# A five-layer attention kernel: norms and value copies on ScalarE, contexts transposed in place in PSUM, another order on TensorE

### What does this kernel compute?

```python
x = norm(x + attn(x, ctx, keys_masked)) * g1 + beta1      # layer 0, 16 heads of 16
x = norm(x + relu(x @ w_ff1 + b1) @ w_ff2 + b2) * g2 + beta2
x = norm(x + attn(x, ctx)) * gamma + beta                 # layer 1
x = norm(x + attn(x, x, causal)) * ln1_g + ln1_b          # layer 2, biases on q, k, v
x = norm(x + attn(x, ctx)) * ln2_g + ln2_b                # layer 3, biases on q, k, v
x = norm(x + top2_of_8_experts(x)) * ln3_g + ln3_b        # router, gelu experts
a = attn(x, ctx, window, one key head) @ Wo + bo          # layer 4
g = silu(concat(a, x) @ Wg + bg); o = a * g + x * (1 - g)
out = rms_norm(o) * rms_w; out -= mean of out over the rows
```

### What was edited?

The norm of the first stage is applied by ScalarE as `y * rstd + nb`, with `nb = -mean * rstd` formed by GpSimd from a negated mean that VectorE leaves. The values' copy out of PSUM goes to ScalarE in all slots of the first stage but those with feed-forward work; the values' biases, which come out of the softmax as a constant, are folded once into a later row of biases. `normalise` transposes the contexts within their own PSUM bank, and reads them from there. On TensorE the keys are projected in two halves, one before and one after the transposition of the rows; in the slot with the feed-forward output alone the transposed scores come ahead of the projections. In the last stage the maxima are turned over into another PSUM bank (`ps_xv`, not `ps_qk`).

```diff
-    def mt_bank(with_qk):
-
-        return ps_qk[:].bitcast(BF16)[:, 0:P] if with_qk else ps_w[:].bitcast(BF16)[:, 2 * (D + P):2 * (D + P) + P]
+
+
+    mt_bank_ff, mt_bank_light = ps_qk[:].bitcast(BF16)[:, 0:P], ps_w[:].bitcast(BF16)[:, 2 * (D + P):2 * (D + P) + P]
+    mt_bank_c = ps_xv[:].bitcast(BF16)[:, 0:P]
...
+                wait(pe, mt_sb, n["t"] - 1)
...
-        def keys(n):
+        def keys(n, halves=range(KC)):
...
-                for o in range(KC):
+                for o in halves:
...
-        def project(n):
-
-            wait(pe, mt_sb, n["t"])
-            if n["l"] != 0:
-                keys(n)
-            values(n, n["t"] + 1)
-            queries(n)
...
-            nc.tensor.transpose(mt_bank(True), mb[:], ident_b[:]).then_inc(mt_psum, 1)
+            nc.tensor.transpose(mt_bank_ff, mb[:], ident_b[:]).then_inc(mt_psum, 1)
+
+        def maxima_t_c(n, ahead):
+
+            wait(pe, maxima_ready, n["t"] + 1)
+            wait(pe, xt_sb, n["t"] + ahead)
+            wait(pe, vz_ready, n["t"] + 1)
+            wait(pe, c_att_sb, n["b"] - 1)
+            nc.tensor.transpose(mt_bank_c, mb[:], ident_b[:]).then_inc(mt_psum, 1)
...
-            wait(pe, o_rows_ready, t)
+            wait(pe, o_scaled, t)
...
                 maxima_t(now, t + 1)
+                if first and tau == NS + 1:
+
+                    attn_loaded(2)
+                    attn_loaded(3)
+                    wait(pe, o_scaled, prev["t"])
+                    for l, n_ in ((2, "L2_xattn_sa_bv"), (3, "L2_xattn_ca_bv")):
+                        for c in range(KC):
+                            last_ = mm(ps_o[:, 2 * (l - 2):2 * (l - 1), :].rearrange("p a b -> p (a b)"),
+                                       col[n_][:, c:c + 1].to_broadcast([P, P]), w_attn[l][3][:, c, :], start=c == 0, stop=c == KC - 1)
+                    last_.then_inc(bv_psum, 1)
+                    pe.wait_ge(bv_ready, 1)
...
                     scores_t(now)
-                    xt(nxt, nxt["t"])
+
                     if first and nxt["s"] == 0:
                         attn_loaded(nxt["l"])
-                    project(nxt)
+                    wait(pe, mt_sb, nxt["t"])
+                    keys(nxt, (0,))
+                    xt(nxt, nxt["t"])
+                    keys(nxt, (1,))
+                    values(nxt, nxt["t"] + 1)
+                    queries(nxt)
                     wo(prev, False, w_free)
                 else:
+                    scores_t(now)
+                    wait(pe, mt_sb, nxt["t"])
+                    wait(pe, qk_lo_ready, nxt["t"])
+                    keys(nxt, (0,))
                     xt(nxt, nxt["t"])
-                    project_qk(nxt, nxt["t"])
-                    scores_t(now)
+                    keys(nxt, (1,))
+                    queries(nxt)
                     values(nxt, nxt["t"] + 1)
                     wo(prev, False, w_free)
                     xt(nn, nn["t"])
...
-                maxima_t(now, now["t"] + (2 if nxt["ok"] else 1))
+                maxima_t_c(now, 2 if nxt["ok"] else 1)
...
+        def norm_apply(kind, n, step, both, n_):
+
+            wait(act, both, n_ + 1)
+            nc.scalar.activation(xn[n["s"]][:], yb[kind][:], ACT.Identity, bias=nb[kind][:], scale=rstd[kind][:]).then_inc(step, 1)
...
-                mt_evac(now, True)
+                mt_evac(now, mt_bank_ff)
+                norm_apply(0, ff, ln_step, rstd_ready, ff["t"])
                 if ff_now:
                     fxt_evac(ff, u_of(ff))
+                norm_apply(1, rk_, ffln_step, ffrstd_ready, rk_["j"] * NS + rk_["s"])
...
+                if ff["ok"]:
+                    norm_apply(0, ff, ln_step, rstd_ready, ff["t"])
...
+                if nxt["ok"] and not ff_now:
+                    wait(act, v_psum, nxt["t"] + 1)
+                    nc.scalar.copy(vz[nxt["p"]][:, :, 0, :], ps_xv[:, D:2 * D].rearrange("p (h d) -> p h d", d=HD)).then_inc(vz_ready, 1)
...
-            src = ps_xv[:, D:2 * D].rearrange("p (h d) -> p h d", d=HD)
-            bv = LAYER[l]["bv"]
-            if bv is None:
-                last = V.tensor_copy(vz[p][:, :, 0, :], src)
-            else:
-                last = V.tensor_tensor(vz[p][:, :, 0, :], src, rows[bv].rearrange("p (h d) -> p h d", d=HD), ALU.add)
-            last.then_inc(vz_ready, 1)
+            V.tensor_copy(vz[p][:, :, 0, :], ps_xv[:, D:2 * D].rearrange("p (h d) -> p h d", d=HD)).then_inc(vz_ready, 1)
...
-            V.transpose(o_rows.rearrange("p a b r -> p (a b r)"), ps_o[:].rearrange("p a q -> p (a q)")).then_inc(o_rows_ready, 1)
+            bank = ps_o[:].rearrange("p a q -> p (a q)")
+            by_rows = bank.rearrange("p (par b r) -> p par b r", par=PAIR, r=ROWS)
+            V.transpose(bank, bank).then_inc(o_rows_ready, 1)
             dve.wait_ge(o_rows_ready, t + 1)
-            V.reciprocal(o_inv[:], o_rows[:, :, :, HD]).then_inc(recip_ready, 1)
+            V.reciprocal(o_inv[:], by_rows[:, :, :, HD]).then_inc(recip_ready, 1)
             dve.wait_ge(recip_ready, t + 1)
-            V.tensor_tensor(o_rows[:, 0].rearrange("p b (par d) -> p par b d", par=PAIR), o_rows[:, :, :, 0:HD],
+            V.tensor_tensor(o_rows.rearrange("p b par d -> p par b d"), by_rows[:, :, :, 0:HD],
                             o_inv[:].unsqueeze(3).to_broadcast([P, PAIR, KC * BANKS, HD]), ALU.mult).then_inc(o_scaled, 1)
             dve.wait_ge(o_scaled, t + 1)
-            V.transpose(oT[:].rearrange("p c q -> p (c q)"), o_rows[:, 0].rearrange("p b r -> p (b r)")).then_inc(ot_ready, 1)
-
-        def norm_stats(kind, y, step, n_):
+            V.transpose(oT[:].rearrange("p c q -> p (c q)"), o_rows.rearrange("p b par d -> p (b par d)")).then_inc(ot_ready, 1)
+
+        def norm_stats(kind, y, step, n_, nm_done):
...
-        def norm_apply(kind, dst, y, step, rs_sem, n_):
-            wait(dve, rs_sem, n_ + 1)
-            V.tensor_scalar(dst, y, mv[kind][:, 0:1], rstd[kind][:], ALU.subtract, ALU.mult).then_inc(step, 1)
+            V.tensor_scalar_mul(nm[kind][:], mv[kind][:, 0:1], -1.0).then_inc(nm_done, 1)
...
-                norm_apply(0, xn[ff["s"]][:], yb[0][:], ln_step, rstd_ready, ff["t"])
                 wait(dve, ff_down, f + 1)
                 wait(dve, xr_ready, rk_["t"] + 1)
+                wait(dve, ffln_step, 5 * f)
                 V.tensor_tensor(yb[1][:], ps_w[:, 0:D], xr[rk_["s"]][:], ALU.add).then_inc(ffln_step, 1)
-                norm_stats(1, yb[1][:], ffln_step, f)
-                norm_apply(1, xn[rk_["s"]][:], yb[1][:], ffln_step, ffrstd_ready, f)
+                norm_stats(1, yb[1][:], ffln_step, f, ffln_nm)
                 normalise(prev)
...
-                if ff["ok"]:
-                    norm_apply(0, xn[ff["s"]][:], yb[0][:], ln_step, rstd_ready, ff["t"])
                 if prev["ok"]:
                     normalise(prev)
                 if nxt["ok"]:
-                    vz_evac(nxt)
+                    if ff["ok"] and ff["l"] == 0:
+                        vz_evac(nxt)
...
+        def root_and_mean(kind, step, n_, nm_done, done, both):
+
+            root(kind, step, 5 * n_ + 4, done)
+            wait(pool, nm_done, n_ + 1)
+            wait(pool, done, n_ + 1)
+            G.tensor_tensor(nb[kind][:], nm[kind][:], rstd[kind][:], ALU.mult).then_inc(both, 1)
...
-                root(1, ffln_step, 5 * f + 4, ffrstd_ready)
+                root_and_mean(1, ffln_step, f, ffln_nm, ffroot_done, ffrstd_ready)
```

More of the change, by code:

```diff
@@ L55 @@
                  "L2_xattn_ln3_b", "L2_xattn_sa_bq", "L2_xattn_sa_bk", "L2_xattn_ca_bq", "L2_xattn_ca_bk",
-                 "L3_xattn_bq", "L3_xattn_bo"]
+                 "L3_xattn_bq", "L3_xattn_bo", "L2_xattn_sa_bv", "L2_xattn_ca_bv"]
 COLS = len(COL_NAMES) * KC + FC + 2 + E * FC
@@ L166, in program @@
                  "L0_xattn_beta2", "L1_xattn_gamma", "L1_xattn_beta", "L2_xattn_sa_bo", "L2_xattn_ln1_g",
-                 "L2_xattn_ln1_b", "L2_xattn_ca_bo", "L2_xattn_ln2_g", "L2_xattn_ln2_b",
-                 "L2_xattn_sa_bv", "L2_xattn_ca_bv"]
+                 "L2_xattn_ln1_b", "L2_xattn_ca_bo", "L2_xattn_ln2_g", "L2_xattn_ln2_b"]
     rows = {}
@@ L188, in program @@
     causal_f = cv([2 * BANKS * P])
-    o_rows = cv([PAIR, KC * BANKS, ROWS])
+    o_rows = cv([KC * BANKS, PAIR, HD])
     pt = Carver(pt_all)([H, P])
@@ L302, in program @@
     c_nm, c_nb = sb("c_nm", [1]), sb("c_nb", [1])
+    nm, nb = [sb(f"nm{i}", [1]) for i in range(2)], [sb(f"nb{i}", [1]) for i in range(2)]
     tt = sb("tt", [8, E])
@@ L316, in program @@
     window_ready = sem("window_ready")
+    bv_psum = sem("bv_psum")
+    bv_ready = sem("bv_ready")
+    ln_nm = sem("ln_nm")
+    ffln_nm = sem("ffln_nm")
+    root_done = sem("root_done")
+    ffroot_done = sem("ffroot_done")
     causal_ready = sem("causal_ready")
@@ L435, in program @@
     LAYER = [
[L436 to L440, removed]
+        dict(scale=1.0 / 16.0, mask="keys", bq=None, bk=None),
+        dict(scale=0.25, mask=None, bq=None, bk=None),
```

(35 more changed lines are left out.)

### Where does the old version spend its time?

How to read it: one execution, slowest core, us unless ns; L and a number is a source line. 1 busy time by engine, 2 the same in 40 slices (tenths; PEclk the granted TensorE clock), 3 DMA queues, 4 the chain that set the end, 5 groups by cost and what they waited for, 6 DMA issues and landing times.

```text
span 2239.3 us, 72637 instructions
## 1 busy us (share of the span) xinstructions
PE 1964.6 (88%) x26040; PEld 1664.2 (74%) x26041; DVE 1579.5 (71%) x3469; ACT 1108.7 (50%) x2836; POOL 1074.5 (48%) x1432
## 2 busy tenths in 40 slices
PE   5988888888888888888888885999999996888887
PEld 4777777767767777777767764999999995666665
DVE  4688788787787787787787784544545454788886
ACT  2355355345354354354354442556565653566665
POOL 3455365465465464465454465140224004777874
PEclk9999999999999999999999996999999996999999
DMA  8401001001001001001000213121111112122120
GB/s 195 174 2 39 7 21 39 8 21 44 7 19 42 6 19 42 6 19 42 6 19 18 97 41 118 59 65 50 59 59 59 40 40 59 56 64 66 59 61 24
DMA packets 97540, 104.65 MB, mean 47 GB/s; under 512 B 23968, under 2 KB 88480, under 8 KB 97184
## 3 DMA queue, kind: packets, MB, share of 16 engines
q1 hardware_dynamic: 88224, 76.22, 11.4%
q0 software_dynamic: 8704, 25.19, 3.6%
q10 hardware_dynamic: 384, 0.01, 0.0%
HBM read 64.94 MB, written 36.44 MB: 45 GB/s over the span
## 4 chain that ended last, share of the span: by engine, by line
PE 48%; issue 20%; DVE 19%; POOL 6%; ACT 3%; DMA 1%; SPq 1%; another core or an unknown queue 1%; DVEq 1%; POOLq 0%; ACTq 0%
PE ps_scores L1106 11%; PE ps_w L1119 9%; DVE mb L1520 8%; PE ps_scores L880 5%; PE ps_xv L785 3%; PE ps_xv L707 3%; ACT pt_all L1272 3%; DVE lower L1508 3%; PE ps_scores L887 2%; PE ps_scores L860 2%; PE ps_qk L801 2%; PE ps_w L930 1%; POOL lower L1975 1%; POOL rstd L1991 1%; PE ps_scores L827 1%
## 5 line engine op out<-in xcount | busy, mean ns | idle before, releaser
L1520 DVE TENSOR_REDUCE mb<-ps_scores 128x16 bf16<-128x2048 f32 x160 | 365.8, 2286 | 57.3 <-PE ps_scores L860 56.4
L1272 ACT ACTIVATE pt_all<-ps_scores 128x512 f32<-128x512 f32 x512 | 267.1, 603 | 73.2 <-PE ps_scores L887 54.2
L1106 PEld LDWEIGHTS ps_scores<-tiles,w_now 128*128 128x128 f32 x2272 | 267.2, 193 | 4.8 <-issue 1.8
L1106 PE MATMUL ps_scores<-tiles,w_now 128*128 128x128 f32 x2272 | 267.8, 277 | 1.2 <-DVE tiles L1811 1.2
L1358 ACT ACTIVATE tiles<-ps_scores,b1s 128x128 f32<-128x128 f32 x568 | 154.2, 383 | 198.3 <-PE ps_scores L1106 182.8
L1991 POOL TENSOR_TENSOR rstd<-ve,neghalf 128x1 f32<-128x1 f32 x192 | 106.9, 557 | 280.5 <-DVE ve L1544 259.2
L1968 POOL TENSOR_TENSOR qbd_all<-qT,consts 128x512 fp32r<-128x512 f32 x160 | 177.6, 1110 | 97.9 <-ACT kT L1258 74.1
L1119 PE MATMUL ps_w<-w_split,g_split 128*128 x1136 | 219.4, 346 | 5.7 <-DVE g_split L1830 5.7
L1975 POOL TENSOR_TENSOR lower<-lower,consts 128x512 fp32r<-128x512 f32 x160 | 166.8, 1042 | 97.4 <-DVE lower L1508 63.0
L1119 PEld LDWEIGHTS ps_w<-w_split,g_split 128*128 128x128 f32 x1136 | 174.9, 190 | 30.4 <-issue 6.4
L917 PE MATMUL ps_o<-pt_all,vz 128*32 128x128 f32 x5120 | 175.4, 278 | 0.0
(11 more groups left out here) (246 smaller groups left out, 4743.0 us busy)
## 6 DMA issues: line engine op xcount, KB each, us to landing
tiles<-sorted_x SPq DMA_DIRECT2D x72, 128.0 KB, 2.0
sorted_y<-tiles SPq DMA_DIRECT2D x71, 128.0 KB, 1.7
w_experts<-in_L_xattn_e_w SPq DMA_DIRECT2D x8, 1024.0 KB, 10.2
w_raw<-in_L_xattn_e_w POOLq DMA_DIRECT2D x8, 1024.0 KB
sorted_x<-zeros SPq DMA_DIRECT2D x8, 640.0 KB
ct_scratch<-cT SPq DMA_DIRECT2D x32, 128.0 KB, 1.7
x_scratch<-x2b_all SPq DMA_DIRECT2D x32, 128.0 KB, 1.7
arena<-x_scratch SPq DMA_DIRECT2D x32, 128.0 KB
```

Of the source, the lines that this page charges most:

```text
L1106: last = mm(ps_s[:, 2 * par + j // 4, P * (j % 4):P * (j % 4 + 1)], w1_now[:, par, c, P * j:P * (j + 1)], xgT[par][:, c, :], start=c == 0, ...
L1272: nc.scalar.activation(pt[:, 4 * g:4 * g + 4, :].rearrange("p h q -> p (h q)"), ps_s[:, g, :], ACT.Exp, bias=bias, scale=LAYER[l]["scale"] ...
L1520: V.tensor_reduce(mb[:].rearrange("p (g r) -> p g r", g=BANKS)[:, :, 0:SLOTS], ps_s[:].rearrange("p g (h k) -> p g h k", h=SLOTS), AX_X, A ...
```

### How fast was the old version?

| | |
|---|---|
| time, median of 3 (lowest to highest) | 2236.9 us (2232.33 to 2238.15) |
| profiled execution, its own time | 2241.17 us |
| its span in the trace | 2239.3 us |
| PE busy / DVE / ACT / POOL, of the span | 88% / 71% / 50% / 48% |
| PE, DVE busy in the 85 us from 606 us (ten light slots) | 73.37 us, 74.16 us |
| PE, DVE busy in the 40 us from 557 us (heavy slots) | 36.34 us, 28.60 us |
| mean granted TensorE clock | 0.972 |

### What did the forecast say?

VectorE, with TensorE's chain close behind, was to bound light slots, TensorE heavy slots, VectorE's gate the last stage. Gains of 30, 32, 12 and 12 us sum to 86, 72 kept: 2165 us, range 2120 to 2215.

### What happened to the run time?

New time over old: 0.9846, so faster.

The kernel takes 2201.01 us (median of 4, 2198.26 to 2205.66) where the kernel before took 2237.53 us (median of 4): a ratio of 0.9846, 95% interval 0.9826 to 0.9866. That is 36.5 us less; 72 were forecast.

The account below looks back on a forecast made before the run.

Parts of the forecast that it names:

- the last stage: Exponentials wait for the gate VectorE opens behind its normalisation; the shorter multiply gives 0.3 to 0.5 us in 32 slots, 12 us.
- the light slots: First stage, VectorE nearly always busy, TensorE's chain close behind: about 0.35 us less in some 88 slots, 30 us.
- the earlier transposition of the maxima: Last stage: turning the maxima over earlier was said not to be on the exponentials' path; no gain counted.
- The heavy slots: TensorE sets the pace: shorter waits give 1.0 us in 32 slots, 32 us; moved transposed scores 1.5 us in 8, 12 us.
- The way to the other side: Slower transposition into PSUM and ScalarE delaying the maxima's copy in light slots: 0.3 us in 160 slots, ending about 2250 us.

### Why it came out as it did

The direction was right and the size was not: 36.5 us were gained where 72 were forecast. (A slot is the work of one sequence in one layer, from the start of its maxima to the next.) The main cause of the 36.5 us is the last stage, 32.2 us shorter, and there the maxima's turn into another PSUM bank: with that part alone put into the kernel before, the last stage fell by 30.7 us and the kernel from 2237.8 to 2215.62. The first stage, for which 74 us were forecast, gave 5.8 us. Two steps failed: the light slots, which made the forecast too large, and the last stage, where a part gained most that had been put at nothing. That the time still came within 36 us of the forecast is luck: the second error hid some 20 us of the first.

**The last stage (forecast 12 us, by the shorter multiply; "the earlier transposition of the maxima is not on that path").** The forecast had the exponentials wait for the gate that VectorE opens. In the kernel before, tanh, which stands ahead of the exponentials in ScalarE's program, waited for the gate only at the two ends of the stage; in the slots between it followed ScalarE's own copy of the rows without a gap, and that copy waits for TensorE, behind the turn of the maxima. Two things lie in the gain. TensorE could turn the maxima only when VectorE had read the low parts (of queries and keys in split precision) from the same bank, 0.92 us of waiting; without that wait the undisturbed slot went from 10.02 to 9.56 us. And the scores now end ahead of GpSimd's gather, an indirect transfer. Before, the gather began 0.24 to 0.30 us behind the start of the last scores in 15 of the 25 slots in the middle of the stage; there the exponentials came 1.6 to 3.1 us behind the scores instead of 0.5, and most of these slots took 10.6 to 11.5 us. The 25 slots took 262.4 us before and 238.9 us with the turn alone; undisturbed, at 10.02 us each, they would have taken 250.5, so I estimate that each of the two things is about half of the gain.

Which kind a slot became hung on VectorE's multiply and the addition that GpSimd runs beside it, which begin within 0.1 us of each other. Where the multiply took 0.43 us the addition took 0.97 to 1.02, and the gather, which comes later in GpSimd's program, began 0.38 us behind the scores or later; where the addition took 0.72 to 0.74 us the multiply took 0.97 to 1.02 and the gather began earlier. So the shorter multiply gave the undisturbed slot nothing: it took 0.43 us there before too. The transposition within PSUM, put alone into the kernel before, made it slower, 2250.07 us: the multiply and the addition (727 ns for 824 in the mean) are then both short, the gather starts earlier, and nearly each slot grows to 11.35 us. With the scores early, as in the whole change, the same short addition harms nothing. When GpSimd's gather was put ahead of the difference that GpSimd also forms in the new kernel, the exponentials were late again in ten of 25 slots; of the 33 us lost there a part is VectorE's wait for the difference (43.5 us in these slots), so that run does not price the late signal.

**The heavy slots (forecast 44 us: 1.0 us in each of 32 slots with the hidden part of the feed-forward layer, 1.5 us in the 8 with its output alone).** They gave 21.3 us. The 8 slots gave 11.9 us, as forecast. The 32 gave 9.4: 0.61 us a slot in the mean of the whole iterations, and less in the first and the last iteration. There a one-off cost of about 5 us, the folding of the values' biases in the first iteration (a slot of 20.30 us for 15.14), was not in the sum. The 1.0 us was drawn from two waits, 1.07 us for the norm and 0.65 us for the low parts. Both are gone, but the first had stood in three slots of four and the second in one, and a wait of 0.45 us at the values, for ScalarE's copy of the turned rows, came in their place.

**The light slots (forecast 30 us: 0.35 us in each of 88).** Here the forecast failed: together they became 15.5 us longer. It was read right for four slots of an iteration: 0.37 to 0.49 us each, 15.0 us in all, with the residual 0.13 us behind the projection in three of them. It was read wrong for the others, in two ways that it had put at nothing. First, three slots of an iteration in which GpSimd scatters rows took 8.8 to 9.2 us, not 8.5, 4.1 us in all. Before, the transposed scores had ended ahead of the scatter, and VectorE was busy anyway when the projection's signal came. Now ScalarE applies the norm while VectorE still takes the maxima, so GpSimd's additions behind the norm begin 1.0 us earlier in the slot, and with them the scatter, which moved from 1.48 to 0.32 us behind the scores' start, onto their signal. Second, the first slot of an iteration went from 8.69 to 12.84 us, 22.2 us in all. (The remaining light slots, next to the jump back, became 4.2 us longer.) Behind a jump back TensorE stands still: 1.3 to 1.6 us before, 2.1 to 2.4 us after. Code is loaded there: in both kernels TensorE went on 2.5 to 3.1 us after a 16 KB packet of instructions had begun to move. The gap is longer now because the queries, 1.16 us of multiplies, ran ahead of it before and stand behind it now. The Trainium skill says, in "Runtime: NRT & Kernel Launch", section "Instruction fetch mechanics", that a taken branch whose target is not among the loaded blocks of code forces a fetch before execution goes on. The trace agrees in that a load and a gap follow each jump, and 20 waits put in front of the program moved the gap from the queries into the rough scores; part of the code behind the jump runs before the gap. On top of that the values' copy, now on ScalarE behind the exponentials, held up the last transposition ahead of the jump by 1.0 us. TensorE was busy 0.63 us of 3.00 there, and the granted clock fell from 2.4 to 1.2 GHz for 3.4 to 6.8 us behind all five jumps (behind one of five before). With the copy back on VectorE in the four slots around the jump the kernel took 2185.89 us, and the clock held behind two of the five jumps. That is 15 us of what was missing; the gap's place was not changed back.

**The way to the other side** (slow transposition into PSUM, ScalarE holding up the maxima's copy) did not happen: the transposition takes 725 ns, about 710 before, and the maxima's copy starts 0.04 us behind the turn in the median of all slots, as before. Its price was also too high by its own figures: 0.3 us in 160 slots are 48 us, which leaves 24 of the 72 us, a time near 2213 us and not 2250.

What stays open: which part of the chip holds TensorE's signals while GpSimd issues an indirect transfer, and why the scatters cost 29 us more behind the expansion of the low queries (2229.96 us with that one move).

### What carries over to other kernels?

Ask of a faster engine not only which wait ends earlier but what of another engine it is moved onto: here an addition shorter by 0.1 us in the mean moved a gather by a fraction of a microsecond, and the last stage took 22 us more. An idle stretch whose releaser the profile cannot name is worth a look across all engines before it is put into a chain; in this case it recurred beside the same GpSimd instruction. Before one part of a change is put at nothing, try it alone: here the turn into another bank gave 30.7 us. And look at the ends of a loop apart from its middle: here a copy that held TensorE up by 1.0 us ahead of the jump back came with a lower clock behind it, and moving it gave 15 us over the run.

### What did the runs show of the hardware?

A signal of TensorE that meets GpSimd's indirect transfer is late at ScalarE and VectorE. The times are counted from the start of the last transposed scores (0.41 us long), over all the kernels here. An indirect transfer that started at 0.38 us or later left the exponentials at 0.43 to 0.51 us when ScalarE was free (with one exception at 0.96). In all 125 cases in which one started between 0.2 us ahead and 0.34 us behind they came at 0.86 to 3.1 us. The residual's wait for the projection showed the same, 0.85 to 1.2 us instead of 0.13. VectorE's work that had no such signal to wait for ran on beside the same transfers: the second of the low parts began at 617.38 us in the new kernel, inside the scatter of 617.23 to 618.28.

VectorE and GpSimd hold each other up where both read SBUF. In 24 of the 25 slots in the middle of the last stage before, a multiply of VectorE with both inputs in SBUF and GpSimd's addition beside it took either 0.43 and 0.97 to 1.02 us, or 0.97 to 1.02 and 0.72 to 0.74 us: one of the two was long. (The other slot had 0.56 and 0.92.) With one input of the multiply in PSUM it took 0.43 us each time, and the addition 744 ns in the mean. The Trainium skill states in "SBUF — State Buffer", section "Who interferes with whom", that a VectorE instruction with two SBUF inputs contends with a GpSimd instruction that reads SBUF; the trace agrees.

TensorE's gap behind the jump back of this large loop goes with a load of code: in each kernel traced here it went on 2.2 to 3.1 us after a 16 KB packet of instructions had begun to move, wherever in the code the gap fell. It stood idle for 0.9 to 2.6 us of that.
